# Two-layer cross-attention and FFN on one core: key parts in (d, h) row order, one transfer for each stack term, constants set by VectorE

## The edit

The rows of the projected key weights are permuted from (head, feature) to (feature, head) within each half of eight heads, with the bias loaded in the same order by two transfers. A term of the stack for eight heads is then one transfer from the 128 rows of a key part, so SyncE issues six for half an image, with no wait among them and no copy within the stack. ScalarE waits for all six before it writes the parts anew, and TensorE waits for the same semaphore. The constants move from GpSimd to VectorE, which sets the padding first and the ones of the stacks last; these are written as float32 words that hold two bf16 ones. ScalarE no longer waits for the constants; TensorE waits for them ahead of the first image's scores, as before.

```diff
--- before.py
+++ after.py
@@ -53,7 +53,10 @@
 PARTS = 3
 TERMS = 6
 STACK = TERMS * DH
+KEY_TERMS = (0, 1, 2, 0, 1, 0)
 MAXROWS = PARTS
+
+TWO_ONES = 1.0 + 16256.0 / 2.0 ** 23
 SUMCOL = DH
 VW = DH + 1
 
@@ -144,13 +147,14 @@
                 sp.dma_start(sc[:, i:i + 1], w[f"L0_xattn_{n}"].partition_broadcast(P)).then_inc(s_in, 16)
             for n in ("bq", "bv", "bo"):
                 sp.dma_start(t[f"{n}_row"][:], w[f"L1_xattn_{n}"].partition_broadcast(S)).then_inc(rows_in, 16)
-            sp.dma_start(t["bk"][:], w["L1_xattn_bk"].rearrange("(c p) -> p c", p=P),
-                         allow_slow_non_contiguous=True).then_inc(rows_in, 16)
+            for k in range(KC):
+                sp.dma_start(t["bk"][:, k:k + 1], w["L1_xattn_bk"][k * P:(k + 1) * P].rearrange("(h d) -> d h", d=DH),
+                             allow_slow_non_contiguous=True).then_inc(rows_in, 16)
             for q in range(4):
                 n = B // 4
                 sp.dma_start(t["X"][:, q * n:(q + 1) * n, :],
                              w["x"][q * n:(q + 1) * n].rearrange("b s d -> s b d")).then_inc(rows_in, 16)
-            sp.wait_ge(rows_in, 16 * 8)
+            sp.wait_ge(rows_in, 16 * 9)
 
         @block.gpsimd
         def _(pool):
@@ -191,7 +195,7 @@
             ch.link(dve.scalar_tensor_tensor(out=t["coef"][:], in0=sc[:, 10:11], scalar=float(D) ** -0.5, in1=sc[:, 5:6],
                                              op0=ALU.mult, op1=ALU.mult))
 
-            dve.wait_ge(rows_in, 16 * 8)
+            dve.wait_ge(rows_in, 16 * 9)
             ch.link(dve.tensor_scalar(t["bq_row"][:], t["bq_row"][:], float(DH) ** -0.5, None, ALU.mult))
 
         @block.scalar
@@ -201,6 +205,10 @@
             act.activation(sc[:, 5:6], sc[:, 3:4], ACT.Exp).then_inc(act_done, 1)
             for i, n in enumerate(names):
                 act.wait_ge(turned_done, i + 1)
+                if n == "wk":
+                    act.activation(t["wkT"][:].rearrange("p c (k d h) -> p (c k) h d", k=KC, d=DH),
+                                   turned[n][:].rearrange("p c (k h d) -> p (c k) h d", k=KC, d=DH), ACT.Copy).then_inc(copied, 1)
+                    continue
                 act.activation(t[f"{n}T"][:], turned[n][:], ACT.Copy).then_inc(copied, 1)
             for i, n in enumerate(quant):
                 act.wait_ge(turnedq_done, i + 1)
@@ -1170,7 +1178,7 @@
 
     c_in, q_in, x_in, x_stored = g.sem("hc_in"), [g.sem(f"hq_in{f}") for f in range(2)], g.sem("hx_in"), [g.sem(f"hx_stored{u}") for u in range(2)]
     m_in = g.sem("hm_in")
-    k_in, kk_in = [g.sem(f"k_stack_in{q}") for q in range(2)], [g.sem(f"k_copies_in{q}") for q in range(2)]
+    k_in = [g.sem(f"k_stack_in{q}") for q in range(2)]
     full, free = [g.sem(f"front_full{r}") for r in range(RING)], [g.sem(f"front_free{r}") for r in range(RING)]
     hi_done, split_done, mid_done = g.sem("k_hi_done"), g.sem("k_split_done"), g.sem("k_mid_done")
     consts, acc_set, mx_chain, mx_ready = g.sem("h_consts"), g.sem("acc_set"), g.sem("mx_chain"), [g.sem(f"mx_ready{f}") for f in range(2)]
@@ -1219,14 +1227,9 @@
 
 
                 sp.wait_ge(split_done, b * len(KB) + (k + 1) * len(BLOCKS) + 2)
-                for h in range(HP):
-                    for p in range(PARTS):
-                        sp.dma_start(KS[u][p * DH:(p + 1) * DH, k * HP + h, :],
-                                     kparts[h * DH:(h + 1) * DH, p, k, :]).then_inc(k_in[k], 16)
-                sp.wait_ge(k_in[k], (b + 1) * 16 * PARTS * HP)
                 heads = slice(k * HP, (k + 1) * HP)
-                sp.dma_start(KS[u][3 * DH:5 * DH, heads, :], KS[u][0:2 * DH, heads, :]).then_inc(kk_in[k], 16)
-                sp.dma_start(KS[u][5 * DH:6 * DH, heads, :], KS[u][0:DH, heads, :]).then_inc(kk_in[k], 16)
+                for place, p in enumerate(KEY_TERMS):
+                    sp.dma_start(KS[u][place * DH:(place + 1) * DH, heads, :], kparts[:, p, k, :]).then_inc(k_in[k], 16)
 
             def turned(order, base):
 
@@ -1337,7 +1340,7 @@
 
                         half = 2 * s // len(MS)
                         pe.wait_ge(q_in[half], (f + 1) * 16)
-                        pe.wait_ge(kk_in[half], (f + 1) * 32)
+                        pe.wait_ge(k_in[half], (f + 1) * 16 * TERMS)
                     h, n = MS[s]
                     c, m = BLOCKS[n]
                     last = pe.matmul(r[0:S, 0:m], QS[u][0:STACK, h, :], KS[u][0:STACK, h, c:c + m], start=True, stop=not masked)
@@ -1470,7 +1473,7 @@
                     if s % len(BLOCKS) == 0 and order is not START:
 
                         k = s // len(BLOCKS)
-                        act.wait_ge(k_in[k], (f + 1) * 16 * PARTS * HP)
+                        act.wait_ge(k_in[k], (f + 1) * 16 * TERMS)
                     k, n = KB[s]
                     c, m = BLOCKS[n]
 
@@ -1516,7 +1519,6 @@
                 act.sem_inc(free[r], 1)
             act.sem_inc(e_done, 2)
             act.sem_inc(pv_done, PRS)
-            act.wait_ge(consts, CONSTS)
             for i in range(len(START)):
                 slot(-1, 1, START, 0, i)
             for i in range(len(FRONT)):
@@ -1535,15 +1537,6 @@
         @block.gpsimd
         def _(pool):
 
-            n = 0
-            for part, value in ((C[:, RUN, :], 0.0), *((V[u][:, RUN, :, SUMCOL:VW], 0.0) for u in range(2)),
-                                *((V[u][:, 0:RUN, :, SUMCOL:VW], 1.0) for u in range(2)),
-                                *((V[u][0:REST, RUN, :, SUMCOL:VW], 1.0) for u in range(2)),
-                                *((KSF[u][STACK:STACK + MAXROWS, 0:H * L], 1.0) for u in range(2)),
-                                *((KSF[u][:, H * L:], 0.0) for u in range(2))):
-                pool.memset(part, value).then_inc(consts, 1)
-                n += 1
-                pool.wait_ge(consts, n)
             pool.sem_inc(split_done, 2)
 
             def split(b):
@@ -1652,6 +1645,14 @@
                     if v in (MAX_UNIT, UNITS):
                         maxima(f, order, v // UNITS)
 
+            for part, value in ((C[:, RUN, :], 0.0), *((V[u][:, RUN, :, SUMCOL:VW], 0.0) for u in range(2))):
+                dve.memset(part, value).then_inc(consts, 1)
+            dve.wait_ge(consts, CONSTS - 8)
+            for part, value in (*((V[u][:, 0:RUN, :, SUMCOL:VW], 1.0) for u in range(2)),
+                                *((V[u][0:REST, RUN, :, SUMCOL:VW], 1.0) for u in range(2)),
+                                *((KSF[u][:, H * L:], 0.0) for u in range(2)),
+                                *((KSF[u][STACK:STACK + MAXROWS, 0:H * L].bitcast(F32), TWO_ONES) for u in range(2))):
+                dve.memset(part, value).then_inc(consts, 1)
             dve.memset(acc[:], 0.0).then_inc(acc_set, 1)
             dve.memset(mparts[:], 0.0).then_inc(mx_ready[1], 1)
             for u in range(2):
```

## The program it belongs to

```python
def _L1_xattn_ref(x, cond, mask, wq, bq, wk, bk, wv, bv, wo, bo):
    q = _w8a8_linear(x, wq, bq).reshape(B, N, H, D).transpose(0, 2, 1, 3)
    k = (cond @ wk.T + bk).reshape(B, L, H, D).transpose(0, 2, 1, 3)
    v = (cond @ wv.T + bv).reshape(B, L, H, D).transpose(0, 2, 1, 3)
    scores = jnp.einsum('bhnd,bhld->bhnl', q, k) * inv_sqrt_d + mask[:, None]
    attn = jax.nn.softmax(scores, axis=-1)
    o = jnp.einsum('bhnl,bhld->bhnd', attn, v)
    o = o.transpose(0, 2, 1, 3).reshape(B, N, C)
    return _w8a8_linear(o, wo, bo)
...
x = x + _L0_xattn_ref(_layernorm(x), L0_xattn_W_qkv, L0_xattn_W_o, ..., ctx_2048, ctx_2048, 54)
x = x + _L0_ffn_ref(_layernorm(x), L0_ffn_gate_w, L0_ffn_w1, ...)
x = x + _L1_xattn_ref(_layernorm(x), ctx_2048, mask_BxSxS2_ff0, L1_xattn_wq, ...)
x = x + _L1_ffn_ref(_layernorm(x), L1_ffn_w_gating, L1_ffn_w_linear)
```

## The kernel as it stood

| | |
|---|---|
| time, median of 3 runs | 3515.42 us (3513.57 to 3520.74) |
| profiled execution, its own time | 3522.79 us |
| its span | 3521.0 us |
| mean granted TensorE clock | 0.934 |
| busy: PE (TensorE) | 3051.8 us, 87% |
| busy: DVE (VectorE) | 2005.4 us, 57% |
| busy: ACT (ScalarE) | 1753.2 us, 50% |
| busy: POOL (GpSimd) | 615.7 us, 17% |

### One profiled run, no edit

How to read it: one execution, slowest core, us unless ns; L and a number is a source line. 1 busy time by engine, 2 the same in 40 slices (tenths; PEclk the granted TensorE clock), 3 DMA queues, 4 the chain that set the end, 5 groups by cost and what they waited for, 6 DMA issues and landing times. The chain is left out here.

```text
span 3521.0 us, 83809 instructions
## 1 busy us (share of the span) xinstructions
PE 3051.8 (87%) x30125; PEld 2078.9 (59%) x30125; DVE 2005.4 (57%) x5791; ACT 1753.2 (50%) x2779; POOL 615.7 (17%) x661
## 2 busy tenths in 40 slices
PE   4789788967999964999999999999999999999527
PEld 3566566654666642566666666666666666666314
DVE  3577877761434340656565655565555556556366
ACT  2444344422334332465555656565656565555438
POOL 0000000000000015323231313232222323231000
PEclk6999899967999986999999999999999999999769
DMA  2423223301001112655455545554555555454211
GB/s 59 135 96 114 93 93 99 111 7 51 24 29 30 30 53 57 128 106 121 94 116 102 119 99 118 102 120 100 114 106 102 120 102 118 94 119 85 58 38 38
DMA packets 108429, 307.97 MB, mean 87 GB/s; under 512 B 32252, under 2 KB 65032, under 8 KB 96904
## 3 DMA queue, kind: packets, MB, share of 16 engines
q1 hardware_dynamic: 108168, 303.96, 37.0%
HBM read 142.22 MB, written 19.66 MB: 46 GB/s over the span
## 5 line engine op out<-in xcount | busy, mean ns | idle before, releaser
L1581 DVE TENSOR_REDUCE block_max<-front 100x1 f32<-100x512 f32 (+1 forms) x1536 | 940.2, 653 | 806.7 <-PE front L1343 806.3
L1499 ACT ACTIVATE probs<-hs 128x800 f32<-128x800 f32 (+1 forms) x768 | 618.9, 835 | 116.1 <-PE hs L1379 114.2
L1343 PE MATMUL front<-k_stack,hq_stack 96*100 96x512 bf16 (+1 forms) x1536 | 520.3, 382 | 40.2 <-DMA k_stack<-k_stack 23.9
L1379 PEld LDWEIGHTS hs<-hq_stack,k_stack 99*128 99x128 bf16 x6144 | 361.5, 99 | 128.4 <-issue 39.2
L1558 POOL TENSOR_TENSOR k_rest<-k_rest,k_parts 128x512 f32<-128x512 f32 (+1 forms) x192 | 211.3, 1101 | 1287.0 <-ACT k_parts L1480 1280.2
L1379 PE MATMUL hs<-hq_stack,k_stack 99*128 99x100 bf16 x6144 | 406.7, 208 | 31.6 <-issue 30.0
L1331 PE MATMUL front<-wvT,hctxT 128*128 128x256 f32 x1536 | 382.1, 392 | 4.3 <-ACT k_rest L1478 3.3
L1326 PE MATMUL front<-hctxT,wkT 128*128 128x512 f32 (+1 forms) x768 | 353.9, 584 | 2.0 <-ACT hctxT L1467 0.8
L1395 PE MATMUL hacc<-probs,values 128*17 128x100 f32 x12288 | 348.3, 251 | 6.8 <-ACT probs L1499 6.1
L1395 PEld LDWEIGHTS hacc<-probs,values 128*17 128x17 f32 x12288 | 247.8, 97 | 156.0 <-issue 131.3
L1484 ACT ACTIVATE values<-front 128x512 f32<-128x512 f32 x192 | 114.6, 597 | 420.0 <-PE front L1331 420.0
(11 more groups left out here) (269 smaller groups left out, 3558.7 us busy)
## 6 DMA issues: line engine op xcount, KB each, us to landing
k_stack<-k_parts SPq DMA_DIRECT2D x1536, 45.1 KB, 2.1
k_stack<-k_stack SPq DMA_DIRECT2D x64, 722.0 KB, 5.5
ctx<-in_ctx_dram SPq DMA_DIRECT2D x32, 1408.0 KB
hctx<-in_ctx_dram SPq DMA_DIRECT2D x32, 1408.0 KB
k_stack<-k_stack SPq DMA_DIRECT2D x64, 361.0 KB, 8.5
mask<-in_mask_BxSxS_ff_dram SPq DMA_DIRECT2D x32, 564.1 KB
q_stacks<-q_stackT SPq DMA_DIRECT2D x32, 300.0 KB, 2.6
hq_stack<-q_stacks SPq DMA_DIRECT2D x64, 150.0 KB, 2.6
```

Of the source, the lines that this page charges most:

```text
L1343: last = pe.matmul(r[0:S, 0:m], QS[u][0:STACK, h, :], KS[u][0:STACK, h, c:c + m], start=True, stop=not masked)
L1379: last = pe.matmul(dst, KSF[u][:, c:c + P], QS[u][:, f * HH + h, :], start=True, stop=not masked)
L1499: act.activation(pr[v % PRS][0:WIDTH[j], :, :], sc[v % 2][0:WIDTH[j], :, 0:HQ * S], ACT.Exp).then_inc(e_done, 1)
L1581: dve.tensor_reduce(bmax[:, h, n:n + 1], r[0:S, 0:BLOCKS[n][1]], AX.X, ALU.max).then_inc(free[i % RING], 1)
```

## Expected

The prediction took TensorE to bound the head attention's steady stretch, leaving gains only in the prologue: 28 us from constants plus 9 us from the first stack, 37 us off 3515.4, giving 3478 us, range 3462 to 3496.

## Timing with the edit

Run time went up by 4.4%.

The changed kernel takes 3675.65 us (median of 4; the kernel before beside it 3518.08 us, median of 4): 157.6 us slower, ratio 1.0445, 95% interval 1.0414 to 1.0475. The profiled execution is one of the four, at 3680.02 us with a span of 3678.2 us.

The account below looks back on a forecast made before the run.

Parts of the forecast that it names:

- the constants: Head attention's prologue: ScalarE waits for no constant, so its first context copy starts near 1325 instead of 1353.20, 28 us less.
- the stack of the first image: Prologue, first image's key stack: six transfers of 361 KB without the wait between take some 16 to 17 us, 9 us less.
- later images hide theirs behind TensorE: Head attention after the first image: key stacking is hidden behind TensorE, so faster stacking can give almost nothing there.
- The stated way to slower: New transfers, each writing 16 partitions, run so slowly that each half image waits 1 us, 64 us in all: 3542 us; slower 0.03.

## Review

### Why the prediction was wrong

It said 3478 us, a gain of 37 us; the kernel takes 3675.65 us instead of 3518.08.

- **Right: the constants.** The claim was that ScalarE's start moves up by 28 us once GpSimd no longer fills the ones rows first. With the constants alone moved, the kernel takes 3481.99 us, 30 us less than the 3512.16 us of before beside it, and the first score for the maxima follows the first transposes after 45.9 us instead of 73.5, which is 27.7 us. VectorE needs 9.69 us for each stack where 11 were estimated, and is done before its first row maximum.

- **Wrong in size: the stack of the first image.** Six transfers were to take 16 to 17 us and save 9, by the rate of the two old copies, 1.08 MB in 9.2 us less 2 us of latency. They took 22.0 us (issue at 1332.53, first score at 1354.54), and the gain was about 4 us (41.7 us from the transposes, against 45.9 with the old stack). Two thirds of the bytes of that measured rate were written to 32 partitions, where sixteen engines reach some 206 GB/s. A term of the stack is 16 partitions, and there they reach 109 to 115 GB/s, in the third of the copies that has this shape (3215 ns for a packet of 23,104 bytes in the kernel before, against 1792) as in the new transfers (422 ns for 2888 bytes). 2.17 MB at 109 GB/s are 19.9 us, and with 2 us of latency (a transfer of 45 KB lands 2.1 us after its issue in the profile before) 21.9. The Trainium skill says this in "SBUF — State Buffer", section "Door 1: The DMA port swizzle": what counts is how many of 16 ports the partitions reach, with 104 GB/s measured for partitions 0 to 15 and 189 for 0 to 31. This trace agrees, with 109 to 115 and about 206.

- **Wrong, and the cause of the outcome: "later images hide theirs behind TensorE".** The stacks do land in time: in the loop TensorE waits for none of them. The prediction left out that TensorE's instructions come through the same DMA engines. The 24 small transfers of a half image, held back by their own issue for 16 us, and the two copies had left the engines gaps, and a row took 187 ns. Six large transfers fill all sixteen engines for about 20 us of each half image of 29 us, at 422 ns a row. In these stretches the blocks of TensorE's own instructions come late. Over all score products, TensorE's idle time in which the profile shows nothing that it waits for ("issue") is 185.6 us, against 32.9 us with only the constants moved, and each of the 63 stops examined ends 1.2 to 2.2 us after a 16,384-byte block of the instruction queue has landed; that the blocks are TensorE's is inferred from this. Then the clock adds to it. After a stop of 5 us TensorE ran mostly at the lower of its two levels (granted clock 0.58 in the next 5 us), and four matmuls took 3.74 us instead of 1.95; for the same 23,556 matmuls of this stretch it is busy 1860.6 us instead of 1805.5. So 153 us of idle time and 55 us of slower matmuls, less 8 us by which the score products begin sooner and 6 us for a wait that no longer occurs, are the 194 us that the new stack costs.

- **What the runs say of the mechanism.** The loss is tied to the shape and the length of the burst, and the stops are of two kinds. At the jump back to the start of TensorE's loop over pairs of images the kernel before stops too, for 2.4 us on average; the changed kernel stops there for 4.3 us (51.7 us in 12 stops). Elsewhere the kernel before hardly stops; the changed kernel does so 51 times, for 117.5 us, and this is the larger part of the loss. With three transfers into 16 partitions and the two old copies, thus bursts half as long, 156 of the 194 us come back: the stops at the jump stay (54.1 us), the others all but go (10.3 us). With one transfer at a time only the stops at the jump are left (62.7 us), and the time is 3701.79 us, because six in a row need 29.6 us and the stack is then late. Added reads from 16 partitions that nobody needed lengthened the stops at the jump from 2.5 to 4.9 us, reads of 3.6 times the bytes from 128 partitions, at about the same occupation of the engines, only to 3.2 us. So at the jump it is above all slow packets, and not busy engines, that hold up the fetch, as far as one profile of each kernel with twelve stops can show. For the other stops this is argued from it and not shown. The Trainium skill's "DMA: Bandwidth & Descriptors", section "Queues, rings and completion order", says that an engine changes between queues only after a packet of several descriptors. By that rule a fetch would wait for descriptors that each take 422 ns instead of 86 to 187; no run here shows the order within an engine, only that beside the narrow reads the block starts 2.3 us after TensorE has stopped, and 0.9 us before it without them. The Trainium skill's "Runtime: NRT & Kernel Launch", section "Instruction fetch mechanics", has instructions refilled by DMA in blocks of 16 KiB, at a cost "mostly hidden". The trace agrees with the blocks (230 packets, 3.77 MB). With "mostly hidden" it agrees away from the jump before the change (one stop of 0.5 us), and disagrees there after it (51 stops, 117.5 us).

- **The stated way to slower had a part of it.** It put 1 us on each half image for slow transfers into 16 partitions, and meant a wait for the stack. The rate was the right suspicion. The wait was another one, for instructions and not for the stack, and the loss was three times as large (194 us against 64).

- **Open.** The loss grows faster than the burst, 37 us at half the length and 194 us at the full one, because the stops away from the jump appear almost only with the long one. How long a burst must be for that, and whether a burst as long but into many partitions would do the same there, was not tried. The added reads show the effect of few partitions on the reading side; extra writes into few partitions were not tried either. With DRAM traffic that kept the engines at a share of 0.87 the stops did not grow, but none of it was in flight at the loop's jump, and TensorE also waited 187 us for stacks there.

### What to carry to other kernels

Before merging small transfers into a few large ones, take the rate from a row with the same number of target partitions, and ask what else uses the DMA engines during the burst. TensorE's instructions are themselves DMA traffic: if "issue" idle time appears where transfers are dense and no wait names them, look at the instruction queue. The gain here was in the constants alone (3482 us); the old small transfers, paced by their issue, disturbed the fetches less.

### What the runs showed of the hardware

- By their median packets, sixteen engines together move 109 to 115 GB/s into 16 partitions, whether a row is 2888 or 23,104 bytes, and some 206 GB/s into 32 (rows of 23,104 bytes); reading 2 KB rows, 105 GB/s from 16 partitions (312 ns) and 381 GB/s from 128 (86 ns).
- TensorE stops for up to 7.7 us when its instructions come late, and goes on 1.2 to 2.2 us after the block has landed; the profile has it as "issue". At the jump of its loop it stops for 2.4 us even in the kernel before.
- A stop of 5 us costs a second time: in the next 5 us the granted clock is 0.58 and four matmuls take 3.74 us instead of 1.95; in the 5 us after that it is back at 1.00.
